# Attention layer: row maxima of two heads at a time from 64-row products

## The diff under test

The maxima of both heads of a pair are taken together, straight from `qk_u`: a tile holds 128 queries of both heads against 512 keys, from two products of 64 rows each, rows 0 to 63 for one head and 64 to 127 for the other. A pair has 16 such tiles (`RANKS`), each reduced by one instruction to 128 x 2; after the last, one more instruction (`join_max`) joins the two halves of the keys. They stand in ten key tiles of heads 0 and 1 for the pair of heads 2 and 3, and in eight of heads 2 and 3 for the next image's first pair. The queries and keys of a pair are made earlier, one projection moves from the start of head 3 to its end, and three waits change.

```diff
-MAX_AT = (2, 2, 2, 3, 3, 4, 4, 5)
+MAX_AT = {1: spread((((0, 4), 2), ((0, 5), 2), ((0, 6), 2), ((0, 7), 2), ((1, 0), 1), ((1, 1), 1), ((1, 2), 1), ((1, 3), 2),
+                     ((1, 4), 2), ((1, 5), 1))),
+          0: spread((((2, 6), 2), ((2, 7), 2), ((3, 0), 2), ((3, 1), 2), ((3, 2), 2), ((3, 3), 2), ((3, 4), 2), ((3, 5), 2)))}
+RANKS = 16
-QK_AT = {1: ((0, 4), (0, 6)), 0: ((2, 4), (2, 6))}
+QK_AT = {1: ((0, 2), (0, 3)), 0: ((2, 4), (2, 5))}
-PROJ_AT = {1: ((3, 0), (3, 1)), 0: ((1, 0), (1, 1))}
+PROJ_AT = {1: ((3, 6), (3, 7)), 0: ((1, 0), (1, 1))}
...
-            def row_scores(sl, b, h, i):
+            def row_scores(sl, pairs, pair, i):
                 if i == 0:
-                    pe.wait_ge(stacked1[h % HEADS0], 4 * DMA * (b + h // HEADS0 + 1))
-                to = sl["max", h % HEADS0, i]
+                    pe.wait_ge(qk_u_ready, 2 * pairs)
+                to = sl["max", pair, i]
...
-                for n in halves:
-                    mm = nc.tensor.matmul(out[:, n], qry1[:, h % HEADS0, i * P:(i + 1) * P], key1[:, h % HEADS0, n],
+                queries, keys = slice(i // 2 * P, (i // 2 + 1) * P), halves[i % 2]
+                for e in range(2):
+                    mm = nc.tensor.matmul(out[:, halves[e]], qk_u[own(e), 0, queries], qk_u[own(e), 1, keys],
                                           start=True, stop=True)
...
-            def turn_max(sl, h):
-                for i in range(5, 8):
-                    it = sl["max", h, i]
-                    pe.wait_ge(it.free, it.filled)
+            def turn_max(sl, pairs, h):
+                pe.wait_ge(max_made, pairs)
...
-                nc.tensor.transpose(out[0:JT, 0:P], neg_max[:], ident[:]).then_inc(to.full, 1)
+                nc.tensor.transpose(out[0:JT, 0:P], neg_max[:, h % 2, :], ident[:]).then_inc(to.full, 1)
             def scores(sl, b, h, j):
...
                 if j == 0:
+                    pe.wait_ge(stacked1[h], 4 * DMA * (b + 1))
                     pe.wait_ge(stacked2[h], 2 * DMA * (b + 1))
...
             def copy_qk(sl, pairs, pair, what):
+                if needed(pairs - 1):
+                    act.wait_ge(max_made, pairs - 1)
...
-            def row_max(sl, h, i):
-                it = sl["max", h, i]
+            def row_max(sl, pair, i):
+                it = sl["max", pair, i]
                 dve.wait_ge(it.full, it.filled)
                 src = it.tile
-                nc.vector.tensor_reduce(neg_max[:, i:i + 1], src[:], AX.X, ALU.max, negate=True).then_inc(it.free, 1)
+                nc.vector.tensor_reduce(part_max[:, i % 2, :, i // 2:i // 2 + 1],
+                                        src[:].rearrange("p (e n) -> p e n", e=2), AX.X, ALU.max,
+                                        negate=True).then_inc(it.free, 1)
+            def join_max(sl, pair):
+                for i in range(RANKS - SLOTS, RANKS):
+                    it = sl["max", pair, i]
+                    dve.wait_ge(it.free, it.filled)
+                nc.vector.tensor_reduce(neg_max[:].rearrange("p e i -> p (e i)"),
+                                        part_max[:].rearrange("p n e i -> p (e i) n"), AX.X, ALU.min).then_inc(max_made, 1)
```

More of the change, by code:

```diff
@@ L31, with spread @@
 HEADS0 = 4
-MAX_AT = (2, 2, 2, 3, 3, 4, 4, 5)
+def spread(counts):
+    return [at for at, count in counts for _ in range(count)]
+MAX_AT = {1: spread((((0, 4), 2), ((0, 5), 2), ((0, 6), 2), ((0, 7), 2), ((1, 0), 1), ((1, 1), 1), ((1, 2), 1), ((1, 3), 2),
+                     ((1, 4), 2), ((1, 5), 1))),
+          0: spread((((2, 6), 2), ((2, 7), 2), ((3, 0), 2), ((3, 1), 2), ((3, 2), 2), ((3, 3), 2), ((3, 4), 2), ((3, 5), 2)))}
+RANKS = 16
 TURN_AT = 6
 V_AT = ((0, 0), (0, 1))
-QK_AT = {1: ((0, 4), (0, 6)), 0: ((2, 4), (2, 6))}
+QK_AT = {1: ((0, 2), (0, 3)), 0: ((2, 4), (2, 5))}
 STATS_AT, GROUP_AT, RSTD_AT, AFFINE_AT = (0, 3), ((0, 5), (0, 7)), (1, 0), (1, 1)
@@ L49, in products0 @@
             order.append(("scores", h, j))
[L50 to L53, removed]
+            order += [("max", pair, i) for pair in range(2) for i in range(RANKS)
+                      if MAX_AT[pair][i] == (h, j) and not (last and pair == 0)]
+            if j == TURN_AT and not (last and h == 3):
+                order.append(("maxT", (h + 1) % HEADS0))
             order += [("v", u) for u in range(2) if V_AT[u] == (h, j)]
@@ L67 @@
 HEAD_ORDER = ([("group", False), ("group", True), ("qk", 0, 0), ("qk", 0, 1)]
-              + [("max", 0, i) for i in range(8)] + [("maxT", 0)])
+              + [("max", 0, i) for i in range(RANKS)] + [("maxT", 0)])
 TAIL_ORDER = [("proj", 0, 0), ("proj", 0, 1)]
@@ L157, in layer0 @@
         v_lo = sb("v_lo", [P, JT, HEADS0 // 2, 3, HD], F32R)
-        neg_max = sb("neg_max", [P, JT])
+        part_max, neg_max = sb("part_max", [P, 2, 2, JT]), sb("neg_max", [P, 2, JT])
         p_f = sb("p_f", [P, WHOLE_RING, N])
@@ L198, in layer0 @@
         stacked2 = [sem(f"stacked2_{h}") for h in range(HEADS0)]
-        const_step, shift_made = sem("const_step"), sem("shift_made")
+        const_step, shift_made, max_made = sem("const_step"), sem("shift_made"), sem("max_made")
         stats_waited, waited = sem("stats_waited"), sem("waited")
@@ L432, in _ @@
             qk(head_slots, 1, 0, 1)
-            for i in range(JT):
-                row_scores(head_slots, 0, 0, i)
-            turn_max(head_slots, 0)
+            for i in range(RANKS):
+                row_scores(head_slots, 1, 0, i)
+            turn_max(head_slots, 1, 0)
             it = head_slots["maxT", 0]
@@ L443, in image @@
                         scores(sl, b, h, j)
[L444 to L449, removed]
+                        for pair in (0, 1):
+                            for i in range(RANKS):
+                                if MAX_AT[pair][i] == (h, j) and not (last and pair == 0):
+                                    row_scores(sl, 2 * b + 3 - pair, pair, i)
+                        if j == TURN_AT and not (last and h == 3):
+                            turn_max(sl, 2 * b + 1 + (h + 1) // 2, (h + 1) % HEADS0)
                         for u in range(2):
@@ L751, in _ @@
             lower_qk(head_slots, 1, 0, 1)
-            for i in range(JT):
+            for i in range(RANKS):
                 row_max(head_slots, 0, i)
+            join_max(head_slots, 0)
             dve.wait_ge(consts_made, 1)
@@ L762, in image @@
                             copy_out(4 * b + h, (h - 1) % HEADS0)
[L763 to L768, removed]
+                        for pair in (0, 1):
+                            for i in range(RANKS):
+                                if MAX_AT[pair][i] == (h, j) and not (last and pair == 0):
+                                    row_max(sl, pair, i)
+                        if j == TURN_AT and not (last and h == 3):
+                            if h % 2:
+                                join_max(sl, (h + 1) // 2 % 2)
+                            place_max(sl, (h + 1) % HEADS0)
                         for u in range(2):
```

## The computation

```python
def layer0(x):                        # B = 16, C = 256, N = 32*32, 4 heads of 64
    xn = group_norm(x, n_weight, n_bias)            # 8 groups
    qkv = einsum('oc,bcn->bon', qkv_w, xn.reshape(B, C, N)) + qkv_b[None, :, None]
    q, k, v = ...                     # each (B, 4, 64, N)
    a = softmax(einsum('bhci,bhcj->bhij', q, k) * 64 ** -0.5, axis=-1)
    o = einsum('bhij,bhcj->bhci', a, v).reshape(B, C, N)
    return x + (einsum('oc,bcn->bon', p_w, o) + p_b[None, :, None]).reshape(x.shape)

def layer1(x):                        # not touched by the change
    x = x + depthwise_conv3x3(x) + conv_b
    x = x + windowed_linear_attention(x)            # windows of 15 x 15, 8 heads
    return x + (x @ wfc1.T + bfc1) @ wfc2.T + bfc2
```

## Where the time went without the edit

| | |
|---|---|
| median of 3 runs | 3075.09 us (3068.26 to 3076.15) |
| profiled execution: time, span | 3069.54 us, 3067.8 us |
| granted TensorE clock, mean | 0.956 of full speed |
| busy over the span | PE 87%, DVE 65%, ACT 63%, POOL 63% |
| row-maximum products (L352) | 1,024, mean 411 ns from start to end |
| row maxima (L646) | 512 reductions, 598.0 us, mean 1214 ns |
| lower parts of the probabilities (L812) | 512, 1222.6 us, mean 2401 ns |

### Its profile

One profiled execution on the slowest core, in us unless ns is written; L12 is line 12 of the kernel. 1 busy time (PEld: TensorE's weight loads), 2 busy tenths in 40 slices (PEclk: granted clock), 3 DMA queues, 4 the chain that ended last, 5 costly groups with the idle time before them and its releaser, 6 DMA issues. The chain is left out here.

```text
span 3067.8 us, 36826 instructions
## 1 busy us (share of the span) xinstructions
PE 2683.1 (87%) x12136; PEld 2124.3 (69%) x12136; DVE 1989.1 (65%) x2013; ACT 1938.1 (63%) x2104; POOL 1943.3 (63%) x810
## 2 busy tenths in 40 slices
PE   4899999999999999999999999985788888788787
PEld 3677777777777777777777777763677667667666
DVE  3565555646556465564655555536988999989983
ACT  3666666676666666666666666663656666666664
POOL 2677767676676776767777767673535544644643
PEclk8999999999999999999999999997889899999999
DMA  3133222322233222422233222302010010010000
GB/s 96 42 80 93 72 58 77 94 68 75 55 92 92 56 75 57 113 69 62 68 73 98 68 62 71 81 26 97 14 55 28 27 55 27 27 55 27 27 28 28
DMA packets 56128, 189.35 MB, mean 62 GB/s; under 512 B 8083, under 2 KB 10390, under 8 KB 56086
## 3 DMA queue, kind: packets, MB, share of 16 engines
q1 hardware_dynamic: 56086, 188.80, 22.7%
HBM read 54.55 MB, written 33.55 MB: 29 GB/s over the span
## 5 line engine op out<-in xcount | busy, mean ns | idle before, releaser
L812 POOL TENSOR_TENSOR p_l<-p_f,p_u 128x1024 fp32r<-128x1024 f32 x512 | 1222.6, 2401 | 567.2 <-ACT p_u L531 565.0
L526 ACT ACTIVATE p_f<-slot 128x1024 f32<-128x1024 f32 x512 | 524.7, 1025 | 472.3 <-PE slot L379 469.1
L646 DVE TENSOR_REDUCE neg_max<-slot 128x1 f32<-128x1024 f32 x512 | 598.0, 1214 | 132.3 <-PE slot L352 131.6
L531 ACT CAST p_u<-p_f 128x1024 fp32r<-128x1024 f32 x512 | 537.6, 1050 | 16.2
L1359 DVE SCALAR_TENSOR_TENSOR x<-y_pad,tap,x 128x1024 f32<-128x1024 f32 x256 | 448.7, 1806 | 7.3 <-ACT x L1206 7.1
L352 PE MATMUL slot<-key,qry 128*128 128x512 f32 x1024 | 316.3, 411 | 84.0 <-DVE yt L679 27.0
L398 PE MATMUL av<-p_l,v_on 128*128 128x512 f32 x1024 | 331.3, 405 | 43.6 <-POOL p_l L812 42.6
L377 PE MATMUL slot<-qry,key 128*128 128x512 f32 x1024 | 327.7, 401 | 14.8 <-DVEq L717 11.0
L1551 POOL TENSOR_SCALAR q_w<-q_w 128x1024 f32<-128x1024 f32 x32 | 88.7, 2773 | 394.0 <-ACT q_w L1241 394.0
L393 PE MATMUL av<-p_u,v_on 128*128 128x512 f32 x1024 | 332.5, 406 | 5.2 <-DVE o_n L664 5.2
L395 PE MATMUL av<-p_u,v_lo 128*128 128x512 f32 x1024 | 327.5, 401 | 0.0
(11 more groups left out here) (171 smaller groups left out, 5075.7 us busy)
## 6 DMA issues: line engine op xcount, KB each, us to landing
qry<-qk_u SPq DMA_DIRECT2D x128, 256.0 KB, 4.8
key<-qk_u SPq DMA_DIRECT2D x128, 256.0 KB, 4.7
xt<-in_x SPq DMA_DIRECT2D x16, 1024.0 KB, 7.1
yt<-in_x SPq DMA_DIRECT2D x16, 1024.0 KB, 4.8
key<-qk_l SPq DMA_DIRECT2D x64, 256.0 KB, 5.0
qry<-qk_l SPq DMA_DIRECT2D x64, 256.0 KB, 4.6
layer_out<-yt SPq DMA_DIRECT2D x16, 1024.0 KB, 4.8
y_in<-layer_out SPq DMA_DIRECT2D x16, 1024.0 KB, 4.8
```

The costliest lines, as they stand in the source:

```text
L526: nc.scalar.activation(p_f[:, g % WHOLE_RING, :], src[:], ACT.Exp, scale=SCALE).then_inc(it.free, 1)
L531: nc.scalar.copy(p_u[:, g % RING, :], p_f[:, g % WHOLE_RING, :]).then_inc(p_u_ready, 1)
L646: nc.vector.tensor_reduce(neg_max[:, i:i + 1], src[:], AX.X, ALU.max, negate=True).then_inc(it.free, 1)
L812: nc.gpsimd.tensor_tensor(p_l[:, g % RING, :], p_f[:, g % WHOLE_RING, :], p_u[:, g % RING, :].bitcast(F32), ALU.subtract).then_inc(p_l_rea ...
```

## A guess before measuring

The prediction took TensorE, working at issue pitch, to bound the attention layer. Its terms, -118 - 30 + 45 + 32 = -71 us, gave 3004 us, range 2945 to 3075.

## On the chip

New time over old: 1.0422, so slower.

| | median us | range | ratio to before (95% interval) |
|---|---|---|---|
| before | 3072.2 | 3068.26 to 3076.15 | |
| after | 3202.14 | 3184.49 to 3211.63 | 1.0422 (1.0393 to 1.0451) |

The change makes the kernel 130 us slower. All of it lies in the attention layer: its last exponential starts at 2192.1 us where it started at 2056.2, and the second layer, which the change doesn't touch, is as long as it was. From the first score product of one image to that of the next (L385 after, L377 before), an image takes (1803.48 - 723.54) / 8 = 134.99 us between 700 and 1820 us of the trace where it took (1816.31 - 811.32) / 8 = 125.62.

A forecast was written before the change was run, and what follows sets the result against it.

The forecast's parts named there:

- The two products of a pair share one issue slot: Attention layer, maximum tiles: two 64-row products on opposite array halves share one 0.23 us pitch, 118 us less.
- That switching is the strongest way to the slower side: In each of 18 key tiles TensorE empties at two 128/64-row switches, 0.16 us each, 92 us; chance one in seven.
- The wait for the projection's addition goes: Ahead of maximum products, TensorE's wait goes as the projection moves to head 3's end; 1.9 us an image, 30 us.
- GpSimd's wait doubles: Key tiles without maxima, head 1's seventh to head 2's fourth: TensorE's 24.5 us wait for GpSimd doubles, 45 us more.
- VectorE's crowded head 0 and earlier copies: Earlier query and key copies and VectorE's crowded head 0 cost perhaps 2 us an image, 32 us in all.

## Afterwards

### Why the prediction was wrong

I forecast 3004 us, faster; the kernel takes 3202 us, where the one before takes 3072.

The main cause is that the spread took away what TensorE did at the start of each head while the sums of the previous head were being copied out of PSUM. Before, three maximum tiles, six products of 0.23 us, stood in key tile 2 of every head, ahead of the first weighing, which overwrites those sums. After, heads 0 and 2 have none there and head 1 one tile, and VectorE has maxima in key tiles 0 and 1 of head 1 ahead of the copy. TensorE then waits 2.86 us in head 0, 2.71 in head 1, 1.15 in head 2 and 0.24 in head 3, 7.0 us an image; between 700 and 1820 us the trace of before has no such wait. With work put back ahead of the waits of heads 0 and 1, and the 64-row products kept, the kernel took 3080.74 us, 121 of the 130 us less; with the old products and merely no maxima in key tile 2, the old kernel took 3140.19.

Point by point:

- **The two products of a pair share one issue slot, 118 us less: wrong in size, nearly all of it.** They do overlap, two in about 0.50 us and four in 0.73. But TensorE works on 128-row products just before and just behind, and going over and back costs: eight products from the scores to the second weighing take 1.80 us with pairs and 1.84 without. The same schedule with 128-row products took 3216.19 us, so the pairs bring about 14 us, and the intervals of the two still touch. The Trainium skill (TensorE: Matmul & The Clock Gate, "Why this matters for your kernels") says that distinct row groups run concurrently; the trace agrees, with four products in 0.73 us. The Trainium skill (TensorEngine Tiling (Array Packing), "Key Properties") says that a change of tiling mode drains TensorE; the trace agrees, with steps of 0.56 and 0.58 us on the way in and out where 0.46 is usual.
- **That switching is the strongest way to the slower side, 0.16 us at each of two switches, one chance in seven: the cost is there, but it is not what made the kernel slower.** Of the 1.80 us the two products ahead and the two behind would take 0.46 us each; that leaves 0.88 us for four maximum products, 0.42 above two shared slots of 0.23, near the 0.32 assumed. It cancels the gain and does no more: with 128-row products, and so no switch, the time stayed at 3216 us.
- **The wait for the projection's addition goes, 30 us less: the line goes, the time doesn't.** In head 1 of the old trace TensorE waited 1.93 us for that addition at the maximum products. VectorE was late there, as now, since the small operations of the normalisation stand ahead of the addition, so the wait moved to the weighing, and with the maxima ahead of the copy it grew to 2.71. The projection that moved to the end of head 3 was not the one that was waited for.
- **GpSimd's wait doubles, 45 us more: wrong.** It fell from 24.5 us in nine images to 9.7 in eight. With the two waits filled and the pace of before almost back it was 9.2 us, so a slower TensorE isn't the reason; what is, no run shows.
- **VectorE's crowded head 0 and earlier copies, 2 us an image: the missing step.** I looked at slots, counted VectorE's work as throughput, and never asked what stands between the last weighing of one head and the first of the next. This term should have had the wait for the copy out of PSUM in it, at 7.0 us an image.

The sum of an image nearly closes without the prediction's terms. An image became 134.99 - 125.62 = 9.4 us longer. TensorE's idle time in it rose from (1120 - 1045.73) x 125.62 / 1120 = 8.3 to (1120 - 997.26) x 134.99 / 1120 = 14.8 us, 6.5 more: the new wait brought 7.1 and waits for slots 1.1, and GpSimd's wait gave 1.6 back. The clock of the stretch, averaged over its 20 us windows, fell from 0.989 to 0.961; if all time at half speed were work that takes twice as long, that is (1 - 0.961) x 134.99 - (1 - 0.989) x 125.62 = 3.9 us, an estimate from above, as TensorE stood idle in some of it. Together 10.4 us, 1.0 more than measured.

What stays open is the clock. In the stretch after the change there are 17 waits of 2.7 to 2.9 us; the first products after 9 of them ran at half speed, and after the other 8 the clock fell to half within 1.5 us. Before the change it fell so, within 1.8 us, after seven of nine waits of 1.93 us. But the old kernel with its maxima moved out of key tile 2 has as much of the new wait, about 7 us an image, and of its nine waits of 2.77 us in the stretch only two were followed by half speed; its clock was 0.997. With two long waits an image, after the change, it was 0.961, and the same with 128-row products; with the one in head 1 alone 0.986; with both filled 0.997. So filling the waits brings the clock back, but what decides whether a wait brings it down stays open.

### What to carry to other kernels

Before work is moved, ask what it hides where it stands: products that look like load may be the filler of a dependency, here the copy out of an accumulator that the next head overwrites, and that wait never shows in the profile as long as it is filled. Small products on halves of the array may pay when many of them follow one another, which no run here shows; four at a time between full-size products gave back in two switches what they saved, and two at a time lost 0.16 us. And an engine that is busy half of the time can still be late at one place: read its order there, not its share.

### What was not expected of the hardware

One VectorE operation of 128 x 2 elements took 2.31 us where the same kind takes 0.16. In the trace after the change it began at 1047.73, just after a GpSimd operation on SBUF operands (1047.62 to 1050.02), and ended with it, at 1050.04. In the changed kernel the line has a median of 2314 ns over 16 images, and the next line, of the same kind, 160 ns. An addition that reads PSUM, at 1044.52, kept its 1.23 us beside such an operation of GpSimd (1043.27 to 1045.66). The Trainium skill (SBUF — State Buffer, "Who interferes with whom") says that VectorE and GpSimd contend for a shared pair of ports, as an exclusive lock; the trace agrees, with 2.1 us lost just ahead of the copy that TensorE waits for. The kernel before has the same delay at a neighbouring line, 2.25 us at 1106.93, so the change didn't bring it; it is a part of why VectorE is late at this place in both. With work put back ahead of both waits it is gone: one of these operations took 0.74 us and the others 0.16 or 0.17, and a part of what that kernel gained in head 1 comes from this.
